# First attention's stacks by transfers, and products, sums and norms on GpSimd, in a four-stage transformer kernel

## The chip, the cores and the metric

The kernel runs on one core of one Trainium2 chip, as one launch. The metric is the device time of that launch in microseconds. The kernel before took 3847.59 us, the median of three runs (3842.85 to 3852.12).

## What is computed

32 sequences of 256 tokens with 128 channels go through four stages, each with a layer norm ahead and a residual around it: a first attention (A), a feed-forward stage (F0), a second attention (B), and the same feed-forward again (F1). In code cut to what matters:

```python
x = x + attn_a(layernorm(x))   # 16 heads of 8, causal
x = x + ffn(layernorm(x))      # silu(x Wg) * (x Wu) Wd, 384 wide, int weights / 127
x = x + attn_b(layernorm(x))
x = x + ffn(layernorm(x))

def attn_a(x):
    q, k, v = split(x @ W_attn.T + b_attn)           # (T, 128) each
    att = softmax(causal(q k.T / sqrt(8)))            # per head, 256 x 256
    return (att v) @ W_proj.T + b_proj

def attn_b(x):                                        # 16 heads of 96 (32 + 64 rotary), values of 32
    nq, ckv = rms(x @ w_cq), rms(x @ w_ckv)
    a1 = causal_attention(q(nq), k(ckv, rotary(x @ w_krope)), v(ckv))
    a2 = attention(q, keys and values of the 32 tokens with the highest x @ w_imp)
    a3 = causal_attention(q, rotary(x @ w_wink), x @ w_winv)
    g = softmax(mean over tokens of x @ w_gate)       # three numbers
    return (g0 a1 + g1 a2 + g2 a3) @ w_proj
```

## The kernel before

The program is written engine by engine, each with its own instruction stream: TensorE (`pe`), VectorE (`dve`), ScalarE (`act`), GpSimd (`pool`) and SyncE (`sp`, which issues the transfers). The work of a sequence is cut into named steps (`A_norm`, `A_qkv:0`, `B_t1:3` and so on). One table, `ORDER`, gives the order of the steps in a turn, and each engine walks the same table and does its own part of each step. A turn mixes three sequences: the newest one's A, F0 and the beginning of B, the previous one's rest of B, and the last one's B_out and F1. 34 turns cover the 32 sequences; the first two and the last two do less. An engine never skips ahead: the order in the table is its order, and semaphores make it wait for others.

TensorE writes to eight PSUM banks. Two are emptied by ScalarE (`by_act`), two by VectorE (`by_dve`), two (`sq`) hold scores of queries by keys of which VectorE takes the negated maxima, and two (`sk`) hold transposed scores that ScalarE exponentiates. Banks of a kind are taken in turn, so a step waits until the last but one before it of its kind is emptied (`fill`).

The steps that matter here:

- **Norms** (`norm`, line 1069): VectorE takes the statistics, GpSimd the power -1/2 (`rsqrt`, line 1369), and VectorE subtracts and multiplies (line 1080). TensorE turns the result (`turn_tokens`, line 535).
- **First attention's queries and keys.** `A_qkv` (lines 641, 1200, 1202) projects 128 tokens at a time to rows of tokens. Its products must be as exact as f32 but are made in bf16: each number is split into three bf16 parts, and the six leading products of parts are summed by stacking six pairs of parts along the contraction, 48 rows for a head of 8. `A_split` makes the six copies: queries on VectorE (lines 1209 to 1212), keys on GpSimd (lines 1377 to 1384). `A_turn` turns the stacks, 64 transposes a turn (line 652) in eight banks, and ScalarE copies them to `qTa` and `kTa` (line 905).
- **Maxima and shift.** `A_max` takes scores (line 547) and maxima (line 1089). `A_m` turns the maxima, and VectorE puts the high and low part of each head's shift into 32 more rows of `qTa` (line 1105); the matching rows of `kTa` hold ones for the head that a row belongs to. `A_t` computes the transposed scores minus the shift with 96 rows (line 563), and ScalarE exponentiates (line 925).
- **Second attention.** The queries' and window keys' rotary parts are products on VectorE (lines 1175, 1176), added on GpSimd (line 1398) and brought to their rows by SyncE (line 463). The shared rotary key is turned (`B_krT`, line 720) and copied to 16 heads by four transfers (line 456), for which `B_max1:0` waits. `B_pv1:g` and `B_pv3:g` (line 580) multiply the weights by the values, and by ones for the denominators, into the two halves of one `by_dve` bank; VectorE inverts the denominators (line 1118), multiplies, and sums into `osum` (lines 1120 to 1125), as it does for the kept tokens (`B_pv2`, line 1140). `B_out` (line 850) projects `osum` in the next turn. `B_rank` (lines 1283 to 1290) finds the 32 tokens to keep, and `B_pos` (line 738) needs it.

```python
for sums in (False, True):
    for tb in range(TB):
        for j in range(G):
            ...
            stationary = ones[:, 0:VD] if sums else use["v"][:, tb, G * g + j, :]
            mm = pe.matmul(b[VD * j:VD * (j + 1), sums * T + tb * P:(sums + 1) * T],
                           stationary, weights,
                           start=(tb == 0), stop=(tb == 1), skip_group_check=True)
```

Of the kernel before, what the change touches and what calls it, by code (L numbers as in the profile page):

```python
# [56 lines left out]
def steps(text):  # L57
# [9 lines left out]
    B_krope A_norm B_qn:0 B_out B_q:0 F1_norm B_krT A_xT B_v:0 B_vw:0 A_qkv:0 B_q:1 B_kn:0 A_split:0 A_qkv:1  # L67
    B_max1:0 A_split:1 F1_xT A_turn:0 B_max1:1 F1_h:0 A_turn:1 B_v:1 B_max1:2 B_rank F1_h:1 A_turn:2 A_turn:3
    B_max1:3 A_turn:4 A_turn:5 A_turn:6 B_q:2 A_turn:7 A_max:0 A_max:1 B_w:0 B_qn:1 A_max:2 A_max:3 B_pos B_kn:1
    A_max:4 A_max:5 B_q:3 A_max:6 B_sel B_keep A_max:7 F1_h:2 B_vw:1 A_max:8 B_wn:0 A_max:9 A_max:10 A_max:11  # L70
    B_max1:4 B_wn:1 A_m B_max1:5 B_max1:6 F1_out A_t:0 B_max1:7 A_t:1 B_max1:8 A_t:2 B_gate A_t:3 B_max1:9 A_t:4
    B_max1:10 A_t:5 B_max1:11 B_ks A_t:6 B_m1 B_max3:0 B_vs B_w:1 A_pv:0 B_soft B_max3:1 A_t:7 B_t1:0 B_w:2
    B_t1:1 B_w:3 A_t:8 A_t:9 B_max3:2 B_ksT B_t1:2 B_max3:3 A_t:10 B_max3:4 A_t:11 B_max3:5 B_t1:3 B_pv1:0
    B_max3:6 A_pv:1 B_t1:4 B_t1:5 A_o B_t1:6 B_pv1:1 A_yT B_t1:7 A_out B_t1:8 F0_norm B_t1:9 B_max3:7 B_pv1:2
    B_s2T:0 F0_xT B_max3:8 B_max3:9 B_s2T:1 F0_h:0 F0_h:1 B_max3:10 B_t1:10 B_max3:11 F0_h:2 B_t1:11 B_m3 B_s2:0
    B_s2:1 B_pv1:3 F0_out B_t3:0 B_n2:0 B_n2:1 B_norm B_t3:1 B_t3:2 B_t3:3 B_t3:4 B_t3:5 B_t3:6 B_pv3:0 B_p2:0
# [1406 lines left out]
```

## Time and profile before

| what | value |
|---|---|
| three runs, median | 3847.59 us |
| the profiled execution | 3848.26 us |
| its span, first to last instruction | 3846.4 us |
| TensorE matmul busy | 3537.6 us (92%) |
| VectorE busy | 2926.3 us (76%) |
| ScalarE busy | 1846.6 us (48%) |
| GpSimd busy | 639.0 us (17%) |
| mean granted TensorE clock | 0.982 |

A busy time is the time in which an engine has an instruction at work. The idle time of an engine is put down to what released it at last. Idle time counts only on the engine that the others wait for in that stretch. A matmul's record ends after the next one has begun, so a piece's cost is read from the distance between the starts of two pieces, not from its length.

### The profile page before, as it was taken

What the parts mean: (1) busy time and instruction counts of PE and PEld (TensorE: products, weight loads), DVE (VectorE), ACT (ScalarE), POOL (GpSimd) and SP (SyncE); (2) the same over time, 40 slices, a digit from 0 to 9 for tenths busy, and PEclk for the clock granted to TensorE, in tenths of its full rate; (3) what the DMA queues carried; (4) which work ended last, traced back from release to release, by engine and by line L of the source; (5) the groups of instructions that cost most, each with busy time, mean ns of one, the idle gap of its engine ahead of it and who ended that gap; (6) DMA issues with size and microseconds to landing.
All of it is one profiled execution on the core that took longest, in us unless ns stands there. A gap on an engine that the chain in (4) does not pass through costs nothing.

```text
span 3846.4 us, 77111 instructions
## 1 busy us (share of the span) xinstructions
PE 3537.6 (92%) x31031; PEld 2575.3 (67%) x31351; DVE 2926.3 (76%) x6320; ACT 1846.6 (48%) x3244; POOL 639.0 (17%) x1032
## 2 busy tenths in 40 slices
PE   2799999999999999999999999999999999999998
PEld 1477666677666677666677666677666677666666
DVE  3577778777777777778777778777778777778776
ACT  1344555444555444545444555444555444555443
POOL 0111111111111111121111111111121111121110
PEclk9899999999999999999999999999999999999999
DMA  2110111110111110111110111110111110111110
GB/s 58 27 28 21 37 37 34 29 29 21 37 37 33 30 29 21 37 37 30 33 29 21 37 37 31 33 29 21 37 37 29 34 29 21 37 37 30 33 28 20
DMA packets 137887, 120.53 MB, mean 31 GB/s; under 512 B 18209, under 2 KB 136737, under 8 KB 137537
## 3 DMA queue, kind: packets, MB, share of 16 engines
q1 hardware_dynamic: 137536, 115.61, 11.7%
q8 instruction: 251, 4.11, 0.4%
q14 instruction: 100, 0.81, 0.1%
HBM read 9.65 MB, written 4.19 MB: 4 GB/s over the span
## 4 chain that ended last, share of the span: by engine, by line
PE 77%; DVE 9%; DMA 4%; ACT 4%; issue 2%; POOL 2%; SPq 1%; DVEq 0%; POOLq 0%; ACTq 0%
PE sk L563 20%; PE by_dve L580 9%; PE sq L547 8%; PE sq L550 5%; PE by_dve L615 5%; PE sk L566 4%; DMA k1T<-shift_b 3%; PE by_act L652 3%; PE by_dve L628 3%; PE by_act L597 2%; PE by_dve L629 2%; ACT kTa L905 2%; PE by_dve L635 2%; PE by_act L622 2%; PE by_act L782 2%
## 5 line engine op out<-in xcount | busy, mean ns | idle before, releaser
L925 ACT ACTIVATE probs<-sk 128x512 f32<-128x512 f32 x1152 | 684.7, 597 | 826.4 <-PE sk L566 683.3
L1118 DVE RECIPROCAL rb<-by_dve 128x256 f32<-128x256 f32 x256 | 449.1, 1754 | 199.2 <-PE by_dve L580 199.2
L1089 DVE TENSOR_REDUCE negs_b<-sq 128x2 f32<-128x512 f32 (+1 forms) x768 | 514.3, 686 | 58.2 <-PE sq L550 53.3
L1398 POOL TENSOR_TENSOR full<-full 128x512 f32<-128x512 f32 x256 | 325.2, 1271 | 873.0 <-DVE full L1176 873.0
L1369 POOL TENSOR_TENSOR rstd<-var,minus_half 128x2 f32<-128x2 f32 (+1 forms) x161 | 122.9, 763 | 1839.4 <-DVE var L1077 1565.9
L563 PE MATMUL sk<-qT,kwT 128*128 128x128 f32 (+1 forms) x2048 | 397.1, 331 | 3.0 <-DMA qT<-shift_b 2.8
L563 PE MATMUL sk<-qT,k1T 128*128 128x128 f32 (+1 forms) x2048 | 398.3, 329 | 0.4 <-DMA qT<-shift_b 0.4
L550 PE MATMUL sq<-mask_q,ident_h 128*128 128x256 bf16 (+1 forms) x1152 | 365.5, 317 | 0.0
L566 PE MATMUL sk<-mask_k,ident_h 128*128 128x256 bf16 (+1 forms) x1152 | 356.6, 310 | 0.0
L563 PEld LDWEIGHTS sk<-qT,kwT 128*128 128x128 f32 x2048 | 307.8, 191 | 53.5 <-issue 12.7
L1089 DVE TENSOR_REDUCE negs_a<-sq 128x2 f32<-128x512 f32 (+1 forms) x384 | 252.3, 687 | 100.3 <-PE sq L550 95.9
L563 PEld LDWEIGHTS sk<-qT,k1T 128*128 128x128 f32 x2048 | 303.9, 191 | 33.1 <-issue 6.3
L1175 DVE TENSOR_TENSOR full<-by_dve,turns 128x512 f32<-128x512 f32 x256 | 176.7, 690 | 90.4 <-PE by_dve L615 49.9
L959 ACT ACTIVATE qT<-by_act 32x512 f32<-32x512 f32 x256 | 150.5, 588 | 153.7 <-PE by_act L622 151.5
L547 PE MATMUL sq<-k1T,qT 96*128 96x128 bf16 (+1 forms) x1024 | 156.4, 256 | 68.6 <-DMA k1T<-shift_b 67.8
L580 PE MATMUL by_dve<-probs,ones 128*32 128x256 f32 (+1 forms) x4096 | 213.4, 326 | 0.0
L547 PE MATMUL sq<-kTa,qTa 48*128 48x128 bf16 (+1 forms) x1024 | 152.7, 250 | 43.3 <-ACT kTa L905 35.5
L959 ACT ACTIVATE k1T<-by_act 32x512 f32<-32x512 f32 x256 | 150.4, 588 | 69.4 <-PE by_act L704 67.1
L959 ACT ACTIVATE kwT<-by_act 32x512 f32<-32x512 f32 x256 | 150.5, 588 | 59.3 <-PE by_act L622 57.0
L1176 DVE TENSOR_TENSOR full<-by_dve,turns 128x512 f32<-128x512 f32 x256 | 174.2, 681 | 0.0
L547 PEld LDWEIGHTS sq<-k1T,qT 96*128 96x128 bf16 x1024 | 76.8, 99 | 135.0 <-DMA k1T<-shift_b 87.2
L550 PEld LDWEIGHTS sq<-mask_q,ident_h 128*128 128x128 bf16 x1152 | 111.7, 97 | 80.4 <-issue 56.5
(226 smaller groups left out, 6834.4 us busy)
## 6 DMA issues: line engine op xcount, KB each, us to landing
qT<-full SPq DMA_DIRECT2D x256, 128.0 KB, 3.0
k1T<-shift_b SPq DMA_DIRECT2D x128, 256.0 KB, 4.7
kwT<-full SPq DMA_DIRECT2D x256, 128.0 KB, 3.0
x<-L_attn_a_x SPq DMA_DIRECT2D x32, 128.0 KB, 2.1
out<-y SPq DMA_DIRECT2D x32, 128.0 KB, 1.8
qT<-shift_b SPq DMA_DIRECT2D x64, 16.0 KB, 2.1
wwink<-c_w_wink SPq DMA_DIRECT2D x1, 768.0 KB, 5.0
wlora<-c_w_dq SPq DMA_DIRECT2D x1, 576.0 KB, 5.2
```

The costliest lines, as they stand in the source:

```text
L547: pe.matmul(b[:, j * w:(j + 1) * w], view(use["q"][0:k, h, qb * P:(qb + 1) * P]), view(use["key"][0:k, h, 0:w]), start=(j == 0), stop=Fals ...
L550: pe.matmul(diagonal, ident_h[:, :], mask_q[:, :].unsqueeze(1).broadcast_to((P, len(hs), P)), start=False, stop=True, skip_group_check=Tru ...
L563: pe.matmul(b[:, j * w:(j + 1) * w], use["key"][0:k, h, kb * P:(kb + 1) * P], use["q"][0:k, h, T - w:T], start=(j == 0), stop=False, skip_ ...
L566: pe.matmul(diagonal, ident_h[:, :], mask_k[:, :].unsqueeze(1).broadcast_to((P, len(hs), P)), start=False, stop=True, skip_group_check=Tru ...
L580: mm = pe.matmul(b[VD * j:VD * (j + 1), sums * T + tb * P:(sums + 1) * T], stationary, weights, start=(tb == 0), stop=(tb == 1), skip_grou ...
L615: mm = pe.matmul(b[:, part * T:(part + 1) * T], w[:, g, part, :], xT, start=True, stop=True)
L925: act.activation(probs[:, slot_of_probs(use["t"], g), t, :], sk[n % 2][:, :], ACT.Exp, scale=use["scale"]).then_inc(s["probs"], 1)
L959: ins = act.activation(dst[ROPE:DB, 2 * G * n + j:2 * G * (n + 1):G, :], bank_of(name, n)[NOPE * j:NOPE * (j + 1), :] .rearrange("p (g t) ...
L1089: dve.tensor_reduce(dst[:, int(m % PIECES > 0), first + hs[0]:first + hs[-1] + 1], sq[n % 2][:, :].rearrange("p (j w) -> p j w", w=w), AX_ ...
L1118: then(dve.reciprocal(rd, b[:, T:2 * T]))
L1175: dve.tensor_tensor(products[:, 0, :, :], b, turns[:, 1:3, :], ALU.mult)
L1398: pool.tensor_tensor(products[:, :, 0, :], products[:, :, 0, :], products[:, :, 1, :], ALU.add)\
```

## The change

Six things are changed together.

1. The projection of the first attention gives queries and keys transposed, on rows of (dimension, head): `A_qk` is two matmuls of 256 tokens with the weights as the stationary operand, and the weights' columns are put in that order ahead of the launch. `A_v` projects the values alone.
2. The split is made on these 128 rows: ScalarE writes the first bf16 part and the f32 value with the bias, VectorE the rest (three operations of 512 columns). Twelve transfers of SyncE bring the parts to their rows of `qTa` and `kTa`, eight rows for each. The transposes, their copies and `A_split` are gone.
3. The shift takes two rows instead of 32, brought by one transfer, and the transposed scores have 66 rows instead of 96.
4. `B_pv1` and `B_pv3` are cut in two: the values go to a `by_act` bank that ScalarE copies, scaled by the gate, and the denominators (`B_sm1`, `B_sm3`) to a `by_dve` bank that VectorE inverts. GpSimd multiplies and adds into `osum`.
5. The last operation of each norm, and the weighing of the kept tokens (`B_n2`), go to GpSimd.
6. The table `ORDER` is new as a whole.

```diff
-    B_krope A_norm B_qn:0 B_out B_q:0 F1_norm B_krT A_xT B_v:0 B_vw:0 A_qkv:0 B_q:1 B_kn:0 A_split:0 A_qkv:1
+    A_norm B_qn:0 B_q:0 B_v:0 B_krope B_out A_xT B_krT F1_norm B_rank A_qk B_vw:0 B_kn:0 F1_xT B_q:1 B_keep
...
+        STACKED = [((0, 1, 2), (0, 3, 5)), ((3, 4), (1, 4)), ((5,), (2,))]
...
+                def stack(_):
+                    for third, (q_parts, k_parts) in enumerate(STACKED):
+                        sp.wait_ge(*at(i, "split", third + 1))
+                        for stacks, of, parts in ((qTa, 0, q_parts), (kTa, 1, k_parts)):
+                            for part in parts:
+                                sp.dma_start(stacks[DA * part:DA * (part + 1), :, :], thirds[:, third, of, :])\
+                                    .then_inc(s["stacked"], 16)
+
+                def a_m(_):
+                    sp.wait_ge(*at(i, *emptied("A_m")))
+                    sp.dma_start(qTa[SA:SA + 2, :, :], shift_a[SA:SA + 2 * H, :]).then_inc(s["shift_set"], 16)
...
-                def a_turn(n):
...
+                def a_qk(_):
+                    b = fill("A_qk", needs=emptied("A_xT"))
+                    for of in range(2):
+                        mm = pe.matmul(b[:, of * T:(of + 1) * T], wqkv[:, of * C:(of + 1) * C], xnT[:, :], start=True, stop=True)
+                    filled(mm)
...
                 def a_max(g):
                     if g == 0:
-                        taken("A_turn", 7)
+                        pe.wait_ge(*at(i, "stacked", 32 * PARTS))
...
+                def a_qk(_):
+                    act.wait_ge(*at(i, *was_filled("A_qk")))
+                    b = bank_of("A_qk")
+                    for of in range(2):
+                        ins = act.activation(thirds[:, 0, of, :], b[:, of * T:(of + 1) * T], ACT.Identity, bias=bqk[:, of:of + 1])
+                    ins.then_inc(s["split"], 1)
+                    for of in range(2):
+                        ins = act.activation(qk[:, of, :], b[:, of * T:(of + 1) * T], ACT.Identity, bias=bqk[:, of:of + 1])
+                    ins.then_inc(s["act_used"], 1)
+
+                def values_scaled(name, g, branch):
+                    n = walk.among((name, g), ("B_pv1", "B_pv3"))
...
+                    act.wait_ge(*at(i, "summed", max(0, n - 1)))
+                    act.wait_ge(*at(i, *was_filled(name, g)))
+                    act.activation(unscaled[:, n % 2, :], bank_of(name, g)[:, 0:T], ACT.Copy, scale=gate[:, branch:branch + 1])\
+                        .then_inc(s["act_used"], 1)
...
-                    dve.tensor_copy(qTa[rows, :, :], shift_a[rows, :].unsqueeze(1).broadcast_to((2 * H, H, T)))\
-                        .then_inc(s["shift_set"], 1)
...
+                def invert(name, g):
+                    n = walk.among((name, g), SUMS)
+                    dve.wait_ge(*at(i, "summed", max(0, n - 1)))
                     b = full_bank(name, g)
...
+                    empties(dve.reciprocal(rb[:, n % 2, :], b[:, 0:T]))
...
+                def a_qk(_):
+                    written("A_qk")
+                    then(dve.tensor_tensor(qk[:, :, :], qk[:, :, :], thirds[:, 0, :, :], ALU.subtract))
+                    dve.tensor_copy(thirds[:, 1, :, :], qk[:, :, :]).then_inc(s["split"], 1)
+                    dve.wait_ge(*at(i, "split", 2))
+                    dve.tensor_tensor(thirds[:, 2, :, :], qk[:, :, :], thirds[:, 1, :, :], ALU.subtract).then_inc(s["split"], 1)
...
+                def normalise(name, n, x, dst):
+                    rsqrt(name, n)
+                    pool.wait_ge(*at(i, "rstd", done("rstd", name)))
+                    for tb in range(TB):
+                        ins = pool.tensor_scalar(dst[:, tb, :], x[:, tb, :], mv[:, tb, 0:1], rstd[:, tb:tb + 1],
+                                                 ALU.subtract, ALU.mult)
+                    ins.then_inc(s["xn"], 1)
...
+                def third_branch(g):
...
+                    then(pool.tensor_tensor(unscaled[:, n % 2, :], unscaled[:, n % 2, :], rb[:, n % 2, :], ALU.mult))
...
+                    pool.tensor_tensor(osum[:, g, :], unscaled[:, n % 2, :], osum[:, g, :], ALU.add).then_inc(s["summed"], 1)
```

How the order moves is shown at three places. First SyncE, where a turn begins. Before: the first group of queries (`B_q:0`), the four copies of the rotated key, then the next group.

```order
L463 DMA qT<-full 32x4x256 [waits s_roped]
L463 DMA qT<-full 32x4x256
L456 DMA k1T<-shift_b 64x4x256 [waits s_act_used]
L456 DMA k1T<-shift_b 64x4x256 x3
L463 DMA qT<-full 32x4x256 [waits s_roped]
```

With the change:

```order
L458 DMA k1T<-shift_b 64x4x256 [waits s_act_used]
L458 DMA k1T<-shift_b 64x4x256 x3
L474 DMA qTa<-thirds 8x16x256 [waits s_split]
L474 DMA qTa<-thirds 8x16x256 x2
L474 DMA kTa<-thirds 8x16x256 x3
L474 DMA qTa<-thirds 8x16x256 [waits s_split]
L474 DMA qTa<-thirds 8x16x256
L474 DMA kTa<-thirds 8x16x256 x2
L474 DMA qTa<-thirds 8x16x256 [waits s_split]
L474 DMA kTa<-thirds 8x16x256
L465 DMA qT<-full 32x4x256 [waits s_roped]
```

Twelve transfers stand between the copies of the key and the second group of queries.

Second TensorE, just ahead of the first `A_max` step. Before: the last transposes of the key stack around `B_q:2`.

```order
L530 LDWEIGHTS ident_h [waits s_k_split,s_act_used]
L652 MATMUL by_act<-ident_h,kstack 96x128 x7
L652 MATMUL by_act<-ident_h,kstack 48x128
L547 MATMUL sq<-kTa,qTa 128x128 [waits s_sq_used,s_act_used]
L547 MATMUL sq<-kTa,qTa 128x128 x3
```

With the change, after `B_q:2`, `B_vw:1`, `B_gate` and two pieces of maxima, come `A_v` (line 665), `F1_h:0` (lines 644, 645), `B_qn:1` (line 638) and `A_max:0`:

```order
L665 MATMUL by_dve<-wqkv,xnT 128x128 [waits s_dve_used,s_act_used]
L665 MATMUL by_dve<-wqkv,xnT 128x128
L644 MATMUL by_dve<-xnT_f,wgate 128x256 [waits s_dve_used,s_act_used]
L645 MATMUL by_dve<-xnT_f,wup 128x256
L638 MATMUL by_act<-nT,wlora 128x256 [waits s_act_used]
L638 MATMUL by_act<-nT,wlora 128x256
L563 MATMUL sq<-kTa,qTa 128x128 [waits s_sq_used,s_stacked]
```

The wait for ScalarE's last copy is now a wait for all twelve transfers.

Third VectorE after `B_out`. Before, `B_rank` (from line 1283) came after the splits and three pieces of maxima:

```order
L1089 TENSOR_REDUCE negs_b<-sq 128x2 [waits s_sq_full]
L1283 ISA work,icol<-imp,ident 128x128 [waits s_act_used]
L1283 ISA icol 128x1
L1285 SCALAR_TENSOR_TENSOR work<-imp,icol,before 128x256 [waits s_dve_step]
L1287 SCALAR_TENSOR_TENSOR work<-imp,icol,work 128x256 [waits s_dve_step]
```

With the change it comes right after the F1 statistics (line 1107 is their last):

```order
L1107 TENSOR_SCALAR var<-mv 128x2 [waits s_dve_step]
L1293 ISA work,icol<-imp,ident 128x128 [waits s_act_used]
L1293 ISA icol 128x1
L1295 SCALAR_TENSOR_TENSOR work<-imp,icol,before 128x256 [waits s_dve_step]
```

and its last row is followed by `A_qk` (lines 1211 to 1214) and `B_q:1` (line 1186):

```order
L1300 TENSOR_SCALAR keep<-rank 128x2 [waits s_dve_step]
L1211 TENSOR_TENSOR qk<-qk,thirds 128x512 [waits s_act_used]
L1212 CAST thirds<-qk 128x512 [waits s_dve_step]
L1214 TENSOR_TENSOR thirds<-qk,thirds 128x512 [waits s_split]
L1186 TENSOR_TENSOR full<-by_dve,turns 128x512 [waits s_dve_full]
```

The ranking has moved ahead of the second group of queries.

## Rows read from the trace of the kernel before

**Rows 1.** The page: the span, and busy us (share of the span) by engine
```profile
span 3846.4 us, 77111 instructions
PE 3537.6 (92%) x31031; PEld 2575.3 (67%) x31351; DVE 2926.3 (76%) x6320; ACT 1846.6 (48%) x3244; POOL 639.0 (17%) x1032
```

**Rows 2.** TensorE's waits: line <- releaser: us in total, times, longest us
```profile
PE sq L547 <- DMA k1T<-shift_b: 67.8, 32, 4.2
PE by_dve L850 <- DVE osum L1140: 42.8, 32, 2.6
PE sq L547 <- ACT kTa L905: 35.5, 32, 1.1
...
PE by_dve L580 <- ACT probs L925: 15.2, 32, 0.7
PE by_dve L535 <- DVE negs_a L1099: 11.2, 32, 1.2
```

**Rows 3.** TensorE's groups (busy us, mean ns | idle before), and the first turn's timeline
```profile
L652 PE MATMUL by_act<-ident_h,qstack 128*96 128x128 bf16 (+1 forms) x1024 | 108.5, 245 | 5.7 <-DVE qstack L1212 1.0
...
L652 PE MATMUL by_act<-ident_h,kstack 128*96 128x128 bf16 (+1 forms) x1024 | 95.6, 226 | 7.4 <-ACT qTa L905 7.4
...
L641 PE MATMUL by_dve<-wqkv,xnT 128*128 128x384 f32 x128 | 55.4, 517 | 4.6 <-ACT xnT L905 0.5
...
82.21 2.41 PE L652 MATMUL by_act<-ident_h,kstack 128*96 128x128 bf16 x16
```

**Rows 4.** TensorE's timeline at a turn boundary (start us, us, engine, line)
```profile
1535.31 2.05 PE L850 MATMUL by_dve<-wproj,osum 128*128 128x128 f32 x16 [1.30 <-DVE osum L1140]
1537.20 1.03 PE L615 MATMUL by_dve<-nT,wlora 96*128 96x256 f32 x4
1538.07 0.38 PE L720 MATMUL by_act<-ident,kr 128*64 128x128 f32 x2
1538.34 0.44 PE L535 MATMUL by_act<-ident,xn 128*128 128x128 f32 x2
...
1546.38 0.40 PE L547 MATMUL sq<-k1T,qT 96*128 96x128 bf16 x4 [2.09 <-DMA k1T<-shift_b]
```

**Rows 5.** SyncE's issues there (us for all xN), and the page's landings (KB, us)
```profile
1541.31 1.20 SPq L463 DMA_DIRECT2D qT<-full  x2
...
1542.56 3.50 SPq L456 DMA_DIRECT2D k1T<-shift_b  x4
...
1546.10 2.69 SPq L463 DMA_DIRECT2D qT<-full  x2
...
qT<-full SPq DMA_DIRECT2D x256, 128.0 KB, 3.0
qT<-shift_b SPq DMA_DIRECT2D x64, 16.0 KB, 2.1
```

**Rows 6.** A stretch just after the wait for k1T: busy us by engine, PEclk the granted clock
```profile
1546.40:1553.00 6.60, 6.60 (x38) 4.87 (x41) 4.77 (x13) 3.40 (x5) 4.64 (x16) 0.74 0.62 127
```

**Rows 7.** VectorE's groups, then VectorE and GpSimd in the timeline
```profile
L1118 DVE RECIPROCAL rb<-by_dve 128x256 f32<-128x256 f32 x256 | 449.1, 1754 | 199.2 <-PE by_dve L580 199.2
...
L1175 DVE TENSOR_TENSOR full<-by_dve,turns 128x512 f32<-128x512 f32 x256 | 176.7, 690 | 90.4 <-PE by_dve L615 49.9 <-DMA kwT<-full 38.5
...
1539.86 0.48 DVE L1071 BATCH_NORM_STATS2 stats<-x 128x6 f32<-128x128 f32 x2
...
1544.54 1.31 POOL L1398 TENSOR_TENSOR full<-full 128x512 f32<-128x512 f32 x1 [2.44 <-DVE full L1176]
...
1544.76 1.23 DVE L1210 TENSOR_TENSOR rest_q<-qk,qstack 128x128 f32<-128x128 f32 x1
...
1548.39 0.41 DVE L1210 TENSOR_TENSOR rest_q<-qk,qstack 128x128 f32<-128x128 f32 x1
...
1553.25 0.28 DVE L1283 CUSTOM_DVE_ANT_0 work<-imp,ident 128x128 f32<-128x128 f32 x1
...
1556.90 0.17 DVE L1290 TENSOR_SCALAR keep<-rank 128x2 f32<-128x2 f32 x1
```

More of the change, by code:

```diff
@@ L66 @@
 ORDER = steps("""
-    B_krope A_norm B_qn:0 B_out B_q:0 F1_norm B_krT A_xT B_v:0 B_vw:0 A_qkv:0 B_q:1 B_kn:0 A_split:0 A_qkv:1
[L68 to L76, printed above, removed]
@@ L77 @@
-    B_xT B_pv3:1 B_t3:7 B_p2:1 B_small B_t3:8 B_rms B_t3:9 B_pv2:0 B_t3:10 B_pv3:2 B_t3:11 B_nT B_pv3:3 B_imp
-    B_pv2:1
+    A_norm B_qn:0 B_q:0 B_v:0 B_krope B_out A_xT B_krT F1_norm B_rank A_qk B_vw:0 B_kn:0 F1_xT B_q:1 B_keep
+    B_pos B_v:1 B_max1:0 B_q:2 B_vw:1 B_gate B_max1:1 B_max1:2 A_v F1_h:0 B_qn:1 A_max:0 A_max:1 B_w:0 A_max:2
+    A_max:3 B_q:3 A_max:4 B_sel F1_h:1 A_max:5 A_max:6 F1_h:2 B_kn:1 A_max:7 A_max:8 B_wn:0 B_max1:3 A_max:9
+    A_max:10 A_max:11 B_wn:1 A_m B_max1:4 B_max1:5 B_ks B_max1:6 F1_out A_t:0 B_max1:7 A_t:1 B_ksT B_max1:8
@@ L79 @@
+    B_pv3:0 B_n2:0 B_t3:4 B_small B_n2:1 B_t3:5 B_t3:6 B_p2:0 B_sm3:0 B_pv3:1 B_t3:7 B_t3:8 B_rms B_sm3:1 B_p2:1
+    B_pv3:2 B_sm3:2 B_t3:9 B_t3:10 B_t3:11 B_pv2:0 B_pv3:3 B_pv2:1 B_sm3:3 B_nT B_imp
 """)
@@ L84 @@
 SLOTS = 3
-_ACT = "A_xT A_turn A_pv A_yT F0_xT B_xT B_small B_imp B_nT B_m1 B_m3 B_kn B_v B_krT B_qn B_vw B_wn B_sel B_ksT B_s2T B_p2 F1_xT"
-_DVE = "A_qkv A_m A_out F0_h F0_out B_gate B_q B_w B_pos B_ks B_vs B_out F1_h F1_out " \
-    "A_o B_pv1 B_pv2 B_pv3"
+_ACT = "A_xT A_qk A_pv B_pv1 B_pv3 A_yT F0_xT B_xT B_small B_imp B_nT B_m1 B_m3 B_kn B_v B_krT B_qn B_vw B_wn B_sel B_ksT B_s2T B_p2 F1_xT"
+_DVE = "A_v A_m A_out F0_h F0_out B_gate B_q B_w B_pos B_ks B_vs B_out F1_h F1_out " \
+    "A_o B_sm1 B_pv2 B_sm3"
 EMPTIED_BY = {**dict.fromkeys(_ACT.split(), "act"), **dict.fromkeys(_DVE.split(), "dve")}
@@ L846, in b_out @@
                 def b_out(_):
-                    b = fill("B_out", needs=emptied_before(*max([("B_pv3", NG - 1), ("B_pv2", NG // 2 - 1)], key=ORDER.index)))
+                    pe.wait_ge(*at(i, "summed", 0))
+                    b = fill("B_out", needs=emptied_before("B_pv2", NG // 2 - 1))
                     for tb in range(TB):
@@ L855, in turn @@
                     A_xT=lambda _: turn_tokens("A_xT", xn, "xn", done("xn", "A_norm")),
-                    A_qkv=a_qkv, A_turn=a_turn, A_max=a_max,
+                    A_qk=a_qk, A_v=a_v, A_max=a_max,
                     A_m=lambda _: turn_tokens("A_m", negs_a, "low_left", 1),
@@ L1317, in turn @@
                 part_of = dict(
-                    A_norm=a_norm, A_qkv=a_qkv, A_split=a_split, A_max=lambda g: maxima("A_max", g, negs_a, SA),
+                    A_norm=a_norm, A_qk=a_qk, A_v=a_v, A_max=lambda g: maxima("A_max", g, negs_a, SA),
                     A_m=a_m,
@@ new lines, in b_n2, with first_branch @@
+                def b_n2(tb):
+                    pool.wait_ge(*at(i, "p2_summed", tb + 1))
+                    pool.tensor_tensor(p2[:, tb, :, :], p2[:, tb, :, :], p2_sum[:, tb, :].unsqueeze(2)
+                                       .broadcast_to((P, H, KEEP)), ALU.mult).then_inc(s["weighed"], 1)
+                def first_branch(g):
+                    n = walk.among(("B_sm1", g), SUMS)
+                    if g == 0 and ("B_out", 0) in walk.order:
+                        pool.wait_ge(*at(i, *was_filled("B_out")))
+                    pool.wait_ge(*at(i, *emptied("B_pv1", g)))
+                    pool.wait_ge(*at(i, *emptied("B_sm1", g)))
+                    pool.tensor_tensor(osum[:, g, :], unscaled[:, n % 2, :], rb[:, n % 2, :], ALU.mult).then_inc(s["summed"], 1)
```

212 lines of the change are left out of this document (86 added, 126 removed).

## The prediction

> **What bounds the kernel now.** Read the busy times first: TensorE is busy 3537.6 of 3846.4 us (92%), VectorE 76%, GpSimd 17% [rows 1]. So what leaves TensorE's queue is gained, unless a wait takes its place. The waits of TensorE come next [rows 2]: in each of 32 turns 2.1 us for the copies of the rotated keys (k1T), 1.3 for the summed branches (osum), 1.1 for the last emptied transpose (kTa), 0.35 for the first attention's maxima and 0.5 for the last exponentials: 173 us in all, 5.4 a turn. A turn lasts some 117 us (3846.4 over 33, the first and the last turns being partial). The grouped instructions show what the transposes cost [rows 3]: 108.5 and 95.6 us, 204.1 together, 6.4 a turn. Then the timeline of one turn boundary gives the distance from one step to the next on TensorE [rows 4], what SyncE needs to issue transfers [rows 5], and how long VectorE's and GpSimd's pieces are [rows 7].
>
> **What goes.** All 2048 transposes of line 652 go, and nothing on TensorE replaces them: 204.1 us. In the very first turn they take 9.6 us (four times 2.41) [rows 3], and of those most is not won: TensorE has nothing else to do there, and twelve issues and a landing (12 x 0.6 and more) stand in their place. I give 7 back. The projection had 2 x 384 columns and has 2 x 256 (A_qk) and 2 x 128 (A_v): the same 768, 55.4 us now [rows 3]; between nothing and a few us, I take 2 off. The first product with the stacked keys has 66 rows instead of 96, but the same columns: nothing. The values and the sums of the denominators were one piece of TensorE work in one bank and are now two, in banks that different engines empty; the matmuls are the same, but where 8 stretches of this kind stood in a turn there are 11 (of the 16 pieces some stand side by side). Going into another kind of matmul costs something that no row isolates: at least nothing, at most less than the 0.27 us that a whole pair of short transposes takes [rows 4]. I take 0.1, so 3 x 0.1 x 32 = 10 us.
>
> **What moves off VectorE and ScalarE.** VectorE loses the splitting of queries (lines 1209 to 1212), the normalising, the products with the reciprocals and the 32-row copy of the shift. None of that is on the path by itself, since VectorE has 24% free; it counts only at the turn boundary, where VectorE's order sets when TensorE gets a bank. The GpSimd work is 0.7 us for 256 columns, an estimate from half of its 1.3 us for 512 [rows 7]; at 17% busy GpSimd covers all of it, except in the chain ahead of B_out. ScalarE loses eight copies of transposes a turn and gains four activations in A_qk and the eight scaled copies of the values. A_qk's bank is held for four activations and B_kn:0 needs it; whatever it waits there is taken out of the wait of 2.5 below, since it stands ahead of it.
>
> **The turn boundary, from the end of the last denominator sums (time 0).** A 512-column piece takes 0.87 us on TensorE (1537.20 to 1538.07), a pair of short transposes 0.27, B_out 1.89 [rows 4].
> - *osum.* VectorE's reciprocal takes 1.76, then GpSimd multiplies and adds, 0.7 each: 3.3 to 3.4. Ahead of B_out TensorE now has a short step, B_imp (half a piece) and three pieces, some 3.5. The wait of 1.3 goes. B_out ends at 5.4.
> - *k1T.* GpSimd, free at 3.4, does the A_norm pieces (0.7 and two of 0.4, estimates from its 1.3 for 512 columns) and adds B_q:0 (1.3), done at 6.3; SyncE issues that group (1.2) and then the keys, from 7.5. From the issue of the keys to the first product with them it is 3.8 us now (1542.56 to 1546.38) [rows 4, 5], so 11.3; TensorE is not there earlier than that. The wait of 2.1 goes.
> - *VectorE's chain, a new wait.* After B_out VectorE adds (0.4, as the 0.41 of a piece of such size), takes the F1 statistics (1.0, twice the 0.48 of its two first instructions), ranks (1553.25 to 1557.07, 3.8), does the three new pieces of A_qk (0.7, 0.5, 0.7, estimates from the 0.69 for 512 columns, a cast being cheaper) and turns B_q:1 (two of 0.69) [rows 7]: 8.7 in all, to 14.1. B_q:2 needs the bank that B_q:1 frees. TensorE's own work up to there is 11.6, so it stands 2.5 us somewhere between B_pos (which needs the rank) and B_q:2. Queued behind it are B_vw:1, B_gate and the maxima, and they are late by as much.
> - *The stack, a new wait.* Twelve transfers stand on SyncE behind the four of the keys, which take 3.5 us to issue: start 11.0. The two issues behind the keys took 2.7 us now, others 0.6 [rows 5]. So 2.7 plus ten of 0.6, 8.7, end 19.7; the last issue starts at 19.1. Landing takes 2.1 for 16 KB and 3.0 for 128 KB [rows 5]; these have 64 KB and I take 2.6: 21.7. TensorE reaches A_max:0 at 14.1 plus 5.0 (B_q:2, B_vw:1, the gate, two maxima, A_v, F1_h:0, B_qn:1), 19.1. Wait 2.6, for the 1.1 of kTa before. Behind these twelve on the queue stand the groups B_q:1, B_q:2, B_w:0 and B_q:3; their readers come after A_max:1, so they hide.
> - *A_m.* It has lost one of its two covers (a piece of maxima) and waits 0.7 for 0.35. The transfer of two rows that follows takes the 2.1 of a small one [rows 5], with 3.3 of work ahead of A_t:0; the copy it replaces is gone. Nothing.
> - *The last exponentials.* B_pv2:0 now stands ahead of B_pv3:3: the 0.5 goes.
>
> Waits after: 2.5 + 2.6 + 0.7 = 5.8 a turn against 5.4: 0.4 x 31 turns = 12 us.
>
> **A price that no row shows** is that of a transfer into eight rows. Bounds for one, by issue and by data: 0.57 to 0.60 (the groups into 32 rows) and 1.35 (the pair behind the keys) [rows 5]. I take 0.60, because ordinary issues of the same 128 runs took that, and keep both ends. A rule of the Trainium skill speaks against this change: by the page SBUF — State Buffer, section "Door 1: the DMA port swizzle (why [64,N] ≈ [32,N])", a transfer's rate goes by how many ports its rows reach, about 27.2 GB/s each, and eight neighbouring rows reach two of them. By it 64 KB take 1.2 us, an estimate from that page, and the sum would come out near no gain, between rivals 1 and 2; no run here shows eight rows.
>
> **Sum:** -204 - 2 + 7 + 10 + 12 = -177 us, against the profiled execution's own 3848.3 us (median of the runs shown 3847.6): **3671 us**.
>
> **Rivals.**
> 1. *The stack is slower, and the kernel with it.* If ten transfers cost 1.35 instead of 0.60, the stack lands 7.5 us later, all of it in front of A_max:0: 31 x 7.6 = 236, so 3907. It decides from 1.17 each: then the 177 are gone (177 / 31 / 10 = 0.57 above 0.60). For it: the issues behind a full queue took 1.35, and so few rows are written. Against: the plain groups of 128 runs took 0.60. Chance 0.10.
> 2. *The same, halfway:* 0.95 each, 3.5 x 31 = 108, 3779. Chance 0.13.
> 3. *The waits are shorter than read, and the clock stays up.* After the wait for the keys the granted clock was 0.74 for 6.6 us [rows 6]: 1.7 us a turn, 53 us. If waits are short and scattered it may stay at full speed; and with both new waits at half (2.4 a turn, 74 us) it is 3544. For it: the 2.1 us stop is gone. Against: the queue in front of A_max:0 has no slack. Chance 0.17.
> 4. *GpSimd holds VectorE up.* One subtraction of 128 columns took 1.23 us at 1544.76 while GpSimd's addition ran from 1544.54, and 0.41 at 1548.39 [rows 7]: 0.82 more. The ranking and A_qk have eight such operations, and the normalising on GpSimd now falls beside them. Up to 2.6 us a turn of it only shifts time from the wait for the stack to the wait for the bank. If all eight meet one, 6.6 us, 4.0 are left: 124 us, 3795. Against: GpSimd works only some 2 us beside the ranking. Chance 0.07. The Trainium skill, page SBUF — State Buffer, section "SBUF: two separate sides", says that a VectorE operation with two SBUF inputs and a GpSimd operation that reads SBUF shut each other out for a whole instruction; by this rule the 1.23 us row is a full block, and the trace agrees.
>
> **Numbers.** My forecast has 0.53. The range holds it and rivals 2 to 4: 3540 to 3805. Rival 1, most of it above, and the tails are left out. A measurement of this kernel tells 0.2% (8 us) from no change. Faster by more: 0.87 (all but rival 1 and a tail of 2); the same 0.02; slower 0.11.
>
> **What would show it.** No transposes of stacks and TensorE's busy time near 3350; no wait for k1T over 0.5 a turn; osum's wait under 0.5; a wait of some 2.5 for VectorE between B_pos and B_q:2, and one of some 2.6 for a transfer in front of the first kTa product; SyncE's issues of qTa and kTa at 0.6 in the middle of the twelve. The forecast is wrong if those issues or landings take twice as long, if the kTa wait is over 8 us a turn, or if VectorE's ranking is much longer than 3.8 us.

## The result and the profile after

The kernel after takes 4055.84 us, the median of four runs (4049.26 to 4071.98), against 3845.41 us for the kernel before beside it: ratio 1.055 (95% interval 1.052 to 1.059). It is 5.5% slower, where 4.6% faster was forecast, and it lies above the range. The profiled execution of the kernel after took 4071.98 us.

The page: the span, and the engines' busy times, which answer to [rows 1].

```profile
span 4070.1 us, 73529 instructions
...
PE 3565.3 (88%) x29111; PEld 2504.8 (62%) x29175; DVE 2555.2 (63%) x5423; ACT 1740.7 (43%) x3371; POOL 1033.3 (25%) x1162
```

TensorE has 1920 instructions fewer, but it is busy 28 us longer. So each instruction takes longer on the mean: the mean granted clock is 0.920, and was 0.982. Next, TensorE's waits, in the form of [rows 2] (total, times, longest):

```profile
PE sq L563 <- DMA kTa<-thirds: 283.7, 32, 13.1
PE by_act L551 <- POOL xn L1386: 57.3, 32, 40.2
PE by_act L723 <- ACT k1T L986: 25.3, 31, 0.8
PE by_act L716 <- ACT qk L954: 24.8, 31, 0.8
...
PE by_dve L551 <- DVE negs_a L1124: 12.4, 32, 1.2
...
PE by_dve L863 <- POOL osum L1414: 3.6, 1, 3.6
```

The waits for the transfers of the rotated key (k1T) and, but for one turn, for osum are gone; the k1T row that is left is ScalarE emptying a bank. In their place the wait for the stack takes 283.7 us: without the first turn's 13.1, 8.7 us in each of 31 turns. TensorE's timeline of one turn boundary shows it, as [rows 4] do for before (start, duration, and in brackets the idle time ahead and its releaser):

```profile
1636.56 0.44 PE L551 MATMUL by_act<-ident,xn 128*128 128x128 f32 x2 [0.42 <-POOL xn L1386]
...
1637.48 1.13 PE L659 MATMUL by_act<-xnT,wqkv 128*128 128x256 f32 x4 [0.26 <-ACT xnT L915]
...
1640.27 1.13 PE L716 MATMUL by_act<-nT,wkv_all 128*128 128x256 f32 x4 [0.80 <-ACT qk L954]
...
1641.45 1.03 PE L631 MATMUL by_dve<-nT,wlora 96*128 96x256 f32 x4
...
1643.87 1.12 PE L723 MATMUL by_act<-wkv_all,nT 128*128 128x512 f32 x2 [0.83 <-ACT k1T L986]
...
1649.46 1.03 PE L638 MATMUL by_act<-nT,wlora 96*128 96x256 f32 x4
1659.44 0.60 PE L563 MATMUL sq<-kTa,qTa 48*128 48x128 bf16 x4 [8.95 <-DMA kTa<-thirds]
...
1661.25 1.92 PE L631 MATMUL by_dve<-xnT_b,wwink 128*128 128x256 f32 x4
```

The last of 1649.46's pieces ends at about 1650.5, and the first product with the stacked keys starts at 1659.44. Behind it, four pieces of the same kind (L631) take 1.92 us; at 1641.45 they took 1.03. SyncE's issues in the same stretch, against [rows 5]:

```profile
1639.02 3.53 SPq L458 DMA_DIRECT2D k1T<-shift_b  x4
1642.60 3.31 SPq L474 DMA_DIRECT2D qTa<-thirds  x3
1645.95 1.93 SPq L474 DMA_DIRECT2D kTa<-thirds  x3
1647.92 1.27 SPq L474 DMA_DIRECT2D qTa<-thirds  x2
1649.23 1.27 SPq L474 DMA_DIRECT2D kTa<-thirds  x2
1650.55 0.61 SPq L474 DMA_DIRECT2D qTa<-thirds  x1
1651.20 0.61 SPq L474 DMA_DIRECT2D kTa<-thirds  x1
```

The twelve issues take 9.2 us and end at 1651.8, in about the time that the prediction gave them: behind the first three (3.31) they take 0.61 to 0.64 each. But the data land 7.6 us after the last issue has ended. The next view is the table of stretches: busy time of PE, PEld, DVE, ACT and POOL, then the granted clock, the DMA engines' share, and GB/s.

```profile
1634.20:1650.50 16.30, 13.99 (x78) 10.32 (x77) 14.74 (x41) 8.11 (x18) 8.47 (x9) 1.00 0.58 100
1650.50:1659.40 8.90, 0.00 (x0) 0.00 (x0) 0.50 (x2) 2.35 (x4) 0.00 (x0) 0.75 0.78 99
1659.40:1662.00 2.60, 2.56 (x10) 1.43 (x11) 1.20 (x2) 0.00 (x0) 0.00 (x0) 0.50 0.26 46
1662.00:1676.00 14.00, 14.00 (x45) 7.91 (x44) 7.60 (x14) 1.34 (x4) 2.52 (x2) 0.52 0.12 37
1676.00:1684.00 8.00, 7.46 (x54) 4.32 (x54) 6.61 (x13) 6.66 (x12) 0.00 (x0) 1.00 0.01 2
```

Inside the wait TensorE and GpSimd run nothing and the others little, while the DMA share is 0.78. During the wait the granted clock falls, and it stays at 0.50 to 0.52 (the lower of the two levels) for 16.6 us behind it, while TensorE is busy throughout. At 1676 it is 1.00 again. By the clock alone the same instructions would take about half of those 16.6 us at full clock, so this turn loses up to some 8 us a second time.

Last, VectorE and GpSimd, in the form of [rows 7]:

```profile
1637.69 0.28 DVE L1293 CUSTOM_DVE_ANT_0 work<-imp,ident 128x128 f32<-128x128 f32 x1
...
1641.39 0.17 DVE L1300 TENSOR_SCALAR keep<-rank 128x2 f32<-128x2 f32 x1
...
1644.64 1.49 DVE L1307 TENSOR_SCALAR onehot<-slots,pos,keep 128x32 f32<-128x32 f32 x2
...
1634.69 1.81 POOL L1386 TENSOR_SCALAR xn<-x,mv,rstd 128x128 f32<-128x128 f32 x2
...
1644.63 1.27 POOL L1426 TENSOR_TENSOR full<-full 128x512 f32<-128x512 f32 x1 [4.17 <-DVE pos L1304]
```

VectorE's ranking takes 3.9 us (1637.69 to 1641.56), where 3.8 were forecast. GpSimd needs 1.81 us for the two halves of a norm. The groups for xn show the price of one half, first VectorE's in the kernel before, then GpSimd's in the kernel after: 0.344 us and 0.851.

```profile
L1080 DVE TENSOR_SCALAR xn<-x,mv,rstd 128x128 f32<-128x128 f32 x128 | 38.6, 344 | 52.4 <-POOL rstd L1369 52.4
...
L1386 POOL TENSOR_SCALAR xn<-x,mv,rstd 128x128 f32<-128x128 f32 x128 | 108.0, 851 | 6.7
```

VectorE's two one-hot operations took 1.49 us beside an addition of GpSimd's; in the kernel before their group's mean was 0.298 us each, and here it is 0.787. The Trainium skill, page SBUF — State Buffer, section "SBUF: two separate sides", says that GpSimd and a VectorE operation that needs the pair of ports they share (one in a 2-port mode, or one with two inputs in SBUF) shut each other out for a whole instruction. The times agree with it: the pair of VectorE's starts with the addition at 1644.6 and ends at 1646.13, 0.23 us after the addition. No run shows which of the two cases the one-hot operation is. It costs little here, as the one-hot rows are not the ones that TensorE waits for.

### The profile page after: what moved, and what is told of

Read it like the earlier page. It is cut to its first block and busy times, and to the rows that moved or that the text cites. A ratio compares the mean times of both kernels' runs of the same rounds, so it can differ in the third digit from the quotient of the medians.

```text
span 4070.1 us, 73529 instructions
## 1 busy us (share of the span) xinstructions
PE 3565.3 (88%) x29111; PEld 2504.8 (62%) x29175; DVE 2555.2 (63%) x5423; ACT 1740.7 (43%) x3371; POOL 1033.3 (25%) x1162
## 5 line engine op out<-in xcount | busy, mean ns | idle before, releaser
L1135 DVE RECIPROCAL rb<-by_dve 128x256 f32<-128x256 f32 x256 | 435.9, 1733 | 171.6 <-PE by_dve L595 167.8
L563 PE MATMUL sq<-kTa,qTa 48*128 48x128 bf16 (+1 forms) x1024 | 199.1, 312 | 289.4 <-DMA kTa<-thirds 283.7
L566 PE MATMUL sq<-mask_q,ident_h 128*128 128x256 bf16 (+1 forms) x1152 | 394.3, 342 | 0.0
L563 PEld LDWEIGHTS sq<-kTa,qTa 48*128 48x128 bf16 x1024 | 70.2, 110 | 435.1 <-DMA kTa<-thirds 296.4
L1186 DVE TENSOR_TENSOR full<-by_dve,turns 128x512 f32<-128x512 f32 x256 | 176.3, 688 | 125.0 <-PE by_dve L631 120.0
L964 ACT ACTIVATE unscaled<-by_act,gate 128x256 f32<-128x256 f32 x256 | 120.6, 471 | 196.6 <-PE by_act L595 150.5
L1193 DVE SCALAR_TENSOR_TENSOR th<-th,by_dve 128x256 f32<-128x256 f32 x195 | 81.6, 419 | 191.8 <-ACT th L943 191.5
L943 ACT ACTIVATE th<-by_dve 128x256 f32<-128x256 f32 x195 | 74.5, 382 | 244.3 <-PE by_dve L645 244.3
```

What stands on the lines that cost most here:

```text
L563: pe.matmul(b[:, j * w:(j + 1) * w], view(use["q"][0:k, h, qb * P:(qb + 1) * P]), view(use["key"][0:k, h, 0:w]), start=(j == 0), stop=Fals ...
L566: pe.matmul(diagonal, ident_h[:, :], mask_q[:, :].unsqueeze(1).broadcast_to((P, len(hs), P)), start=False, stop=True, skip_group_check=Tru ...
L1135: empties(dve.reciprocal(rb[:, n % 2, :], b[:, 0:T]))
L1186: dve.tensor_tensor(products[:, 0, :, :], b, turns[:, 1:3, :], ALU.mult)
```

## The experiments

Two causes are in play: **R**, the rows to which a part of the stack is written slow its data; and **C**, an idle wait of TensorE costs a lowered clock behind it as well. Some of the expectations name rivals to R: **Q**, the transfers are slow for a reason that has nothing to do with rows; and **N**, any rows short of a full spread are as slow as eight neighbouring ones. Each kernel is the kernel after with the edit shown, except the two that start from the kernel before.

**1. Every sixth row.** The order of the 48 rows in a stack is free, since queries and keys have the same. So part p can go to rows p, p+6, p+12 and so on, with the same bytes and the same issues.

```diff
-sp.dma_start(stacks[DA * part:DA * (part + 1), :, :], thirds[:, third, of, :])
+sp.dma_start(stacks[part:KA:PARTS, :, :], thirds[:, third, of, :])
```

> The changed kernel with one edit: part p of a stack goes to rows p, p+6, ..., p+42 instead of rows 8p to 8p+7; queries and keys use the same rows, so the products are the same. Same twelve transfers, same 128 runs of 512 B, same issue order. Theory R (the twelve are slow because each writes into eight neighbouring rows): the data keep up with the issues of 0.61 us, the wait for kTa falls from 8.9 us a turn to 1 to 3, the clock after it recovers, time 3640 to 3720. Theory Q (they are slow because of what they stand behind, or because runs of 512 B or a part of the DMA engines set the rate): nothing changes, 4056 within 1%.

Measured: 3865.99 us, ratio 1.0045 (1.0026 to 1.0063). First SyncE's first and last issue of the stack, then TensorE's first product with it:

```profile
1671.92 3.32 SPq L474 DMA_DIRECT2D qTa<-thirds  x3
...
1680.53 0.61 SPq L474 DMA_DIRECT2D kTa<-thirds  x1
...
1683.05 0.39 PE L563 MATMUL sq<-kTa,qTa 48*128 48x128 bf16 x4 [3.24 <-DMA kTa<-thirds]
```

From the first issue to the first product it is 11.1 us, where the kernel after took 16.8 (1642.60 to 1659.44), and the wait is 3.2 us. R holds and Q fails: with the same bytes and issues, the rows alone make 5.7 us of the 8.9. The data now land 1.9 us after the last issue, so the queue of issues is the limit, as the prediction had assumed. The stretch of the twelve issues, first in the kernel after, then here, shows the data themselves:

```profile
1642.60:1651.80 9.20, 7.06 (x39) 5.04 (x39) 7.98 (x18) 4.71 (x11) 2.53 (x2) 1.00 0.77 113
...
1671.90:1681.10 9.20, 7.09 (x40) 5.07 (x39) 8.00 (x18) 4.70 (x11) 2.53 (x2) 1.00 0.66 140
```

With eight neighbouring rows the DMA engines are busier (0.77 against 0.66) and move less (113 GB/s against 140). So they don't lack work; their packets take longer. But a wait of 3.2 us is just over the 1 to 3 expected, and the time is 146 us above the upper end. The stretches behind the wait say why:

```profile
1683.50:1686.00 2.50, 2.50 (x11) 1.04 (x10) 1.77 (x3) 0.00 (x0) 0.00 (x0) 0.76 0.62 107
1686.00:1700.00 14.00, 14.00 (x49) 8.37 (x49) 8.22 (x15) 3.04 (x7) 2.52 (x2) 0.56 0.12 38
1700.00:1710.00 10.00, 9.45 (x80) 6.25 (x78) 7.79 (x15) 6.64 (x12) 0.73 (x1) 1.00 0.06 16
```

A wait of 3.2 us is followed by a clock of 0.76 for 2.5 us and then 0.56 for 14 us, much as the wait of 8.9 was.

**2. No stack.** The twelve transfers and the wait for them are left out; the stacks hold zeros, so the first attention's scores aren't computed.

```diff
-for third, (q_parts, k_parts) in enumerate(STACKED):
+for third, (q_parts, k_parts) in enumerate(()):
...
-pe.wait_ge(*at(i, "stacked", 32 * PARTS))
```

> The changed kernel without the twelve transfers and the wait for them: the stacks' 48 rows are set to zero once, so the first attention's scores are all zero; the rest is computed as before. Both theories: this is what the rest of the change is worth with the stack free: TensorE's busy time 3340 to 3370 as forecast, time 3590 to 3660. If it stays above 3700, something other than the stack costs as well.

Measured: 3578.3 us, ratio 0.929 (0.928 to 0.931), 12 below the lower end expected. The page:

```profile
span 3576.1 us, 73114 instructions
...
PE 3356.2 (94%) x29111; PEld 2402.9 (67%) x29175; DVE 2543.5 (71%) x5423; ACT 1740.8 (49%) x3371; POOL 1033.5 (29%) x1162
```

TensorE runs the same 29111 matmuls as in the kernel after, in 3356.2 us instead of 3565.3: 209 us of the kernel after's busy time are the lowered clock (0.920 against 0.991). The wait was 284. Together they are 493, and the two spans differ by 494 (4070.1 less 3576.1). That closes the account of the stack; that the 209 are the clock, and not something that the transfers do to TensorE, experiments 3 and 5 show.

**3. The wait filled.** 36 matmuls of 512 columns run on TensorE ahead of the wait, into a bank that is overwritten. They compute nothing that is used, and only keep the engine at work.

```diff
+for _ in range(FILLERS):
+    pe.matmul(sq[n % 2][:, :], ident_h[:, :], mask_k[:, :].unsqueeze(1).broadcast_to((P, 4, P)), ...)
 pe.wait_ge(*at(i, "stacked", 32 * PARTS))
```

> The changed kernel with 36 matmuls of 512 columns into the free sq bank placed between B_qn:1 and the wait for the stack, so that TensorE works through the wait; the stack lands when it did. If the lowered clock after the wait (0.52 for 14 us, 0.50 for 2.6 us) is a cost of its own, some 7 to 8 us a turn come back: 4056 - 32 x 7.5 = 3816. If the wait alone is the cost and the clock is not, 4056.

Measured: 3902.45 us (3880.78 to 3905.66), clock 0.980. The stack lands no sooner (17.4 us from the first issue to the first product in one turn), and still 153 us are gained: C is a cost of its own. It is 86 us short of the 3816 expected. The fillers take 7.94 us a turn, 254 in all; without them TensorE's busy time is 3393, so of the 209 us for the clock 172 come back and 37 don't. TensorE's busy time and the 34.4 us of wait that remain are 3681.6, where experiment 2's busy time and the old wait would be 3640 (3356 + 284).

**4. Norms back on VectorE.** The subtraction and product of each norm as in the kernel before.

```diff
-ins = pool.tensor_scalar(dst[:, tb, :], x[:, tb, :], mv[:, tb, 0:1], rstd[:, tb:tb + 1], ...)
+ins = dve.tensor_scalar(dst[:, tb, :], x[:, tb, :], mv[:, tb, 0:1], rstd[:, tb:tb + 1], ...)
```

> The changed kernel with the last operation of the four norms back on VectorE (two of 0.34 us instead of two of 0.85 on GpSimd, with VectorE waiting for the power). Theory R and Q: the stack's wait sets the turn, so within 0.3% of 4056; the small waits for xn on TensorE (0.42 a turn) move. If moving the norms cost by itself, it would be 10 to 30 us faster.

Measured: 4064.82 us, ratio 1.055 (1.052 to 1.057): the same as the kernel after. The stack's wait falls to 148.1, and new ones of 57.3 (kr), 44.0 (keep), 42.6 (xn, the first turn's in the main) and 19.3 (full) stand ahead of it. They are all inside the time that the stack takes, so TensorE mostly idles elsewhere. Its waits are 64 us shorter in all, but it is busy 58 us longer (3623.2) for the same matmuls.

**5. Every sixth row, and fillers.** Experiments 1 and 3 together, with 14 fillers.

> Spread rows (as e1) and 14 matmuls of 512 columns in the 3.3 us wait that is left. In e1 the wait was 116.6 us in all, but TensorE's busy time was still 182 us over that of e2. Theory C (the lowered clock after a wait of 3 us is that 182 us): the clock stays up, time 3866 - 170 = about 3690, although TensorE does more work and the stack lands no earlier. Rival (TensorE's busy time is longer for another reason, such as what the transfers do to it): 3866 or a little more.

Measured: 3702.8 us, ratio 0.962 (0.961 to 0.964), clock 0.989. Against experiment 1 that is 163 us, from matmuls whose result nobody reads. It is C's forecast within 13 us. The 14 fillers take 3.19 us a turn, 102 in all; without them TensorE's busy time is 3461 - 102 = 3359, the 3356 of experiment 2 with the transfers in place. The rival (the transfers make TensorE slower) fails.

**6 and 7. Every sixth row, and useful work in place of fillers.** The order puts steps that need no stack ahead of `A_max:0`; in 7 a piece is also put between the maxima, and two others ahead of `A_t:0`.

```diff
-A_v F1_h:0 B_qn:1 A_max:0 A_max:1 B_w:0 A_max:2
-A_max:3 B_q:3 A_max:4 B_sel F1_h:1 A_max:5 A_max:6 F1_h:2 B_kn:1 A_max:7 A_max:8 B_wn:0 B_max1:3 A_max:9
-A_max:10 A_max:11 B_wn:1 A_m B_max1:4 B_max1:5 B_ks B_max1:6 F1_out A_t:0 B_max1:7 A_t:1 B_ksT B_max1:8
+A_v F1_h:0 B_qn:1 F1_h:1 B_sel F1_h:2 B_kn:1 B_wn:0 A_max:0 A_max:1 B_w:0 A_max:2
+A_max:3 B_q:3 A_max:4 A_max:5 F1_out A_max:6 A_max:7 B_max1:3 A_max:8 A_max:9
+A_max:10 A_max:11 B_wn:1 A_m B_max1:4 B_max1:5 B_ks B_max1:6 B_max1:7 B_max1:8 A_t:0 A_t:1 B_ksT
```

(shown: 7; in 6, `F1_out` and the two last `B_max1` pieces stay behind the maxima.)

> Spread rows, and in the order table F1_h:1, B_sel, F1_h:2, B_kn:1 and B_wn:0 moved ahead of A_max:0, some 4 us of work on TensorE that doesn't need the stack. The wait for kTa falls from 3.6 us a turn to under 0.5; if theory C holds, the lowered clock goes with it, and the time comes near e2's 3578 plus what the denser maxima cost (VectorE needs 0.6 for each, TensorE 0.45): 3590 to 3650. If the clock falls anyway: 3700 to 3760.

Measured: 3752.83 us, ratio 0.976 (0.974 to 0.977), clock 0.956. The stack's wait is gone (10.4 us, nearly all of it the first turn's), but the time is 103 us above what C was to give, and inside the range for a clock that falls anyway. What now stands between the maxima is thin, and TensorE waits 41.6 us for VectorE's maxima (negs_a, 45 times, 1.2 us at the longest). Its busy time, 3485.7, is 130 us above experiment 2's for the same matmuls. One turn shows where: from 1530 to 1535 us TensorE is busy 3.81 of 5 us, with no wait longer than 1.19; over the next ten its clock is 0.56 and 0.50, though it is busy 4.74 and 5.00 of each five. So the lowered clock doesn't need one long wait; it came here behind several short ones. Whether these waits or the thin work between them brought it isn't shown.

> As e6, with F1_out moved between the maxima as well (1.3 us of TensorE for 0.4 of VectorE) and B_max1:7 and B_max1:8 ahead of A_t:0 in its place. Expected within 0.5% of e6; faster by up to 1 us a turn if the maxima are bound by VectorE there.

Measured: 3696.26 us, ratio 0.961 (0.959 to 0.963), clock 0.985, 1.5% faster than experiment 6, where 0.5% or up to 1 us a turn was expected. This is faster than both kernels, and it has no fillers. Against experiment 6 TensorE's busy time falls by 79 us (3407.1), for the same matmuls, while its idle time grows by 19: what is gained is clock, not waiting. Its waits:

```profile
PE sq L563 <- DVE negs_b L1114: 34.8, 64, 1.3
...
PE sq L563 <- DVE negs_a L1114: 18.3, 53, 0.6
PE sq L563 <- DMA kTa<-thirds: 11.0, 3, 9.9
```

**8. The kernel before without its transposes.** The 64 transposes a turn and ScalarE's copies of them are left out; the stacks hold zeros, so the first attention's scores aren't computed. Nothing else moves.

> The kernel before without its 64 transposes a turn and their copies (stacks set to zero once, so the first attention's scores are all zero), all else and its order as before. If the term of 204 us is sized right: 3848 - 204 - 36 (kTa's wait) = 3608, up to 40 lower if the clock dip after that wait goes too. If the transposes were partly hidden behind other waits, 3700 or more.

Measured: 3877.93 us (3857.75 to 3888.80), ratio 1.007 (1.005 to 1.009). 204 us of TensorE's work are gone, and the kernel isn't faster. Its waits, and two stretches of two different turns:

```profile
PE sq L547 <- DVE negs_b L1090: 92.9, 35, 3.1
PE sq L547 <- DMA k1T<-shift_b: 67.5, 32, 4.1
PE by_dve L851 <- DVE osum L1141: 42.8, 32, 2.6
```

```profile
1580.00:1590.00 10.00, 9.38 (x56) 6.43 (x57) 9.49 (x18) 5.20 (x10) 3.45 (x3) 1.00 0.18 55
...
1700.00:1710.00 10.00, 10.00 (x32) 5.55 (x30) 4.42 (x8) 3.23 (x7) 1.26 (x1) 0.50 0.08 25
```

The transposes had covered VectorE's ranking, which stands ahead of a maximum in VectorE's order: with them gone TensorE waits 92.9 us for negs_b, where the kernel before has 2.3. Its busy time is 3518.7, and would be 3333 at the old clock (3537.6 less 204.1): 185 us for the clock, now 0.937. Without transposes, with that, and with the kTa wait of 35.5 gone, 3846.4 - 204 + 185 + 91 - 35 = 3883 against a span of 3887.0. Not every turn pays alike: behind a wait of 2.60 us for negs_b (up to 1580.62) the clock stayed at 1.00, and a turn later, behind one of 3.06 (up to 1692.09), a stretch has 0.50. What decides that isn't shown here.

**9. Every other row.** Part p in every other row of a block of 16.

> Part p of the first attention's stacks goes to every other row of a block of 16 (parts 0 and 1 share rows 0 to 15, and so on) instead of eight neighbouring rows or every sixth row. Theory R (a transfer's rate goes by the reach of the rows that it is written to): twice the reach of eight neighbouring rows, so about twice their 54 to 80 GB/s, which is as much as SyncE's issues ask for (64 KB every 0.6 us, 107 GB/s). The wait for the stack is then between 3.2 us (every sixth row) and 5 us a turn, and the time 3860 to 3920. Rival, Theory N (what costs is that a transfer has eight rows of one neighbourhood, and anything under a full spread is as slow): the wait stays at 8 to 9 us and the time at 4000 to 4060.

Measured: 3931.29 us, ratio 1.022 (1.020 to 1.024). The stack's wait is 150.9 us, 4.5 a turn. The first issues of the stack and the first product with it in one turn:

```profile
1685.24 3.29 SPq L474 DMA_DIRECT2D qTa<-thirds  x3
...
1697.86 0.61 PE L563 MATMUL sq<-kTa,qTa 48*128 48x128 bf16 x4 [4.74 <-DMA kTa<-thirds]
```

It takes 12.6 us from first issue to first product. So it lies between every sixth row (11.1) and eight neighbouring rows (16.8), as R says, and N fails; the time is 11 us above R's range. Spreading over twice the rows wins three quarters of the way.

**10. The kernel before, its key wait filled.** Nine fillers ahead of the wait for the copies of the rotated key; nothing of the change.

> The kernel before, with nine matmuls of 512 columns (their result is overwritten) on TensorE where it waits 2.1 us for the copies of the rotated key. Theory C (an idle wait also costs a lowered clock afterwards): the stop there is filled, the granted clock of 0.74 in the 6.6 us behind it rises to about 1, and the kernel gains up to 1.7 us a turn, 53 us: 3795 to 3830. Rival (the lowered clock there costs nothing, since VectorE's chain sets the pace of that stretch): 3840 to 3860, the time as it was, or slower by the fillers that outlast the wait.

Measured: 3807.84 us, ratio 0.989 (0.987 to 0.991). TensorE's timeline at the wait, then the stretch behind it:

```profile
1525.16 2.10 PE L832 MATMUL sq<-mask_k,ident_h 128*128 128x512 bf16 x9
1527.34 0.40 PE L548 MATMUL sq<-k1T,qT 96*128 96x128 bf16 x4
```

```profile
1527.34:1534.00 6.66, 6.66 (x55) 5.15 (x59) 6.28 (x17) 4.32 (x7) 4.73 (x16) 1.00 0.63 129
```

The stretch that had a clock of 0.74 [rows 6] has 1.00. Less the fillers (32 x 2.10 = 67), TensorE's busy time is 3490, 48 less than before, for 40 us of time.

## Why the prediction was wrong

**The step that failed is the price of a transfer of the stack.** The prediction took ordinary issues of 0.60 us, into 32 rows, as the price of the transfer. The issues did take 0.61, but eight neighbouring rows take their data more slowly: 16.8 us from the first issue to use, where 10.7 were forecast (11.0 to 21.7). The wait was 8.7 us a turn instead of 2.6: 6.1 x 31 = 190 us. That is a price of 1.21 us for each of ten (0.60 and 0.61 more), just over the point of 1.17 from which rival 1 was to decide. By itself it would have made 3861, about the time of the kernel before. The start was off too, without harm: counted from the end of the last denominator sums (1629.9) the issues begin at 12.7 us instead of 11.0, but TensorE is ready for the stack at 20.6 instead of 19.1. The rule of the Trainium skill that the prediction named and didn't follow (page SBUF — State Buffer, "Door 1: the DMA port swizzle (why [64,N] ≈ [32,N])") was the better guide. By its figures twelve transfers of 64 KB, at two ports of 27.2 GB/s, take 14.5 us, an estimate from that page; with the 2.1 of a small landing [rows 5] that makes 16.6. The trace agrees, with 16.8. In experiments 1 and 9 rows that reach further made the stack faster, in the order that this rule gives; that the ports are the reason, and not something else that goes with neighbouring rows, they don't show.

**A term was left out.** A wait on TensorE was priced at its own length. The view of a stretch behind a wait had shown the second cost (0.74 for 6.6 us, 53 us a run [rows 6]), but it was used only in a rival, as something to gain. In the kernel after it is 209 us (experiment 2 against after). 190 + 209 = 399 us make up the miss: the profiled execution is 401 us above the 3671 (the medians put it at -177 forecast and +210 measured, 387 apart). What is left nearly cancels: 13 more for the first turn's wait, and 12 less for the rest of the kernel, by experiment 2.

**VectorE's chain wait (2.5 us) was there in size, not in kind.** Its terms add up to 8.5 us and not 8.7, which makes the wait 2.3. The waits scattered between the summed branches and `B_q:2` are 0.42 + 0.26 + 0.80 + 0.83 = 2.3 us, and they are for GpSimd and ScalarE (xn, xnT, qk, k1T); VectorE's ranking held nothing up. Only the 0.80 for `A_qk`'s bank had been named, as a part of the 2.5. The prediction had costed GpSimd's part of a norm at 0.4 us for 128 columns; it is 0.85.

**What stood.** The wait for k1T and that for osum went (3.6 us of osum are left), the negated maxima's is 0.4 a turn for 0.7 forecast, the ranking is 3.9 us. TensorE's busy time in experiment 2, at a mean clock of 0.991, is 3356, for "near 3350". With no stack at all the sum would have been 3671 - 2.6 x 31 = 3590, and experiment 2 took 3578. The first turn came out worse than thought: 13.1 us of waiting for the stack and 5 more for GpSimd's norm stand for the 9.6 of transposes, a loss of some 9 where a gain of 2.6 was taken.

**The term of 204 us** held in the new order with the stack free (experiment 2). In the old order the same work, taken away, won nothing (experiment 8). It was cover for VectorE's chain and kept the clock up. The prediction asked what waits would take its place, but not what its absence does to the clock.

**Rivals.** Rival 1 (3907, chance 0.10) had the right mechanism, a slower stack. Of its two grounds, that so few rows are written held, and the 1.35 of issues behind a full queue did not: the issues stayed near 0.6 behind the first three, and the data came late. It took 7.5 us a turn for the measured 6.1, and lacks the 209 of the clock. Rival 2's 0.95 each is too low. One of the prediction's own signs of being wrong came true, a kTa wait of over 8 us a turn (8.7). Rival 4, GpSimd against VectorE, showed in single rows but in no wait of TensorE's. Rival 3's clock ran the other way.

## What to carry to other kernels

Price a wait on TensorE at its length plus what the granted clock loses behind it, and read that loss from a stretch behind a wait that is already in the trace; look for it behind a run of short waits too. Price a transfer by its issue and by its data apart, and look at how many rows, and which, it writes: where the order of rows is free, spread them. Before counting removed work as won, name what it was covering; and put steps that need nothing new into a wait that is left.

## What the runs showed of the hardware

- A wait of 3.2 us on TensorE (experiment 1) was followed by 14 us at a granted clock of 0.56, and one of 8.9 us by 16.6 us at 0.50 to 0.52. So the shorter wait cost nearly as much behind it as the longer.
- A stretch of 5 us with TensorE busy 3.81 and no wait over 1.19 us (experiment 6) was followed by ten at a clock of 0.56 and 0.50.
- Matmuls without any use made the kernel before 1.1% faster, and the kernel with spread rows 4.2% faster (3865.99 to 3702.80).
- The same 768 KB, by the same twelve issues, took 16.8, 12.6 or 11.1 us from first issue to use, in eight neighbouring rows, every other row, or every sixth. While they were issued the DMA engines moved 113 GB/s at a share of 0.77 in the first case, and 140 at 0.66 in the last.
- GpSimd's subtraction and product of 128 x 128 with two scalars a row took 0.851 us, VectorE's 0.344.
- Not settled: why experiment 8 shows the full clock behind a wait of 2.6 us in one turn and 0.50 in the next, behind one of 3.1.
